# Routed experts: a small table for the first four blocks, and row loads that wait by a loaded value

**Profiler page.** The page is one execution under the profiler, slowest core; times in us unless marked ns, Lnnn a source line. Parts: engine busy times, 40 slices in busy tenths (PEclk is TensorE's granted clock), DMA queues, the critical chain, the costliest instruction groups (busy, mean ns, idle before and its releaser), DMA issues. The chain is left out here.

```text
span 1385.8 us, 33121 instructions
## 1 busy us (share of the span) xinstructions
PE 1311.8 (95%) x10531; PEld 1039.6 (75%) x10532; DVE 814.2 (59%) x1708; ACT 776.1 (56%) x3019; POOL 560.5 (40%) x678
## 2 busy tenths in 40 slices
PE   6999999999999869999999999998299999999997
PEld 5998888988889747777777777776166666667665
DVE  5645555445554557888898888886333433443443
ACT  6767677676676537777777777776022222222221
POOL 1556554544545122323444444445413333333333
PEclk9999999999999989999999999999589999999999
DMA  7143333433223253442333433335896555655655
GB/s 274 48 158 127 123 114 106 132 102 114 91 98 121 76 182 131 160 145 99 130 129 116 141 126 129 130 108 178 285 299 111 99 102 104 101 101 103 105 98 79
DMA packets 82636, 179.22 MB, mean 129 GB/s; under 512 B 11184, under 2 KB 12720, under 8 KB 81968
## 3 DMA queue, kind: packets, MB, share of 16 engines
q1 hardware_dynamic: 49760, 98.60, 21.2%
q0 software_dynamic: 23024, 60.86, 19.3%
q10 hardware_dynamic: 9808, 19.21, 5.0%
HBM read 93.93 MB, written 89.49 MB: 132 GB/s over the span
## 5 line engine op out<-in xcount | busy, mean ns | idle before, releaser
L1590 POOL DMA_INDIRECT out<-d_y,d_idx_out x71 | 110.7, 1559 | 253.7 <-DMA out<-d_y,d_idx_out 168.0
L1010 ACT ACTIVATE b_probs<-b_bank,b_neg_max 128x128 f32<-128x128 f32 x512 | 181.5, 399 | 31.2 <-DVE b_neg_max L1128 31.2
L255 ACT ACTIVATE a_probs<-a_bank,a_neg_max 128x64 f32<-128x64 f32 x512 | 152.7, 407 | 77.6 <-DVE a_neg_max L351 77.6
L1699 PE MATMUL d_bank<-halves,d_xg_T_hi 128*128 x568 | 186.1, 409 | 2.4 <-DVE d_xg_T_lo L1637 2.4
L429 PE MATMUL a_bank<-a_x_hi,wqkv_hi 128*128 128x256 f32 x512 | 146.6, 286 | 12.7 <-DVE wqkv_lo L303 10.2
L429 PE MATMUL a_bank<-a_x_hi,wqkv_lo 128*128 128x256 f32 x512 | 146.4, 286 | 0.0
L429 PE MATMUL a_bank<-a_x_lo,wqkv_hi 128*128 128x256 f32 x512 | 146.1, 285 | 0.0
L1641 DVE TENSOR_TENSOR d_hidden<-d_gate,d_bank 128x256 f32<-128x256 f32 x71 | 29.9, 421 | 189.5 <-ACT d_gate L1540 189.5
L898 POOL TENSOR_TENSOR b_rstd<-b_var,b_minus_half 128x1 f32<-128x1 f32 x64 | 35.8, 560 | 258.8 <-DVE b_var L1087 217.1
L255 ACT ACTIVATION_READ_ACCUMULATOR a_probs<-a_bank,a_neg_max 128x1 f32 x512 | 138.6, 301 | 0.0
L248 ACT ACTIVATE a_k_blk<-a_bank,a_bqk_sb 32x256 f32<-32x256 f32 x256 | 119.3, 466 | 33.4 <-PE a_bank L429 30.2
(11 more groups left out here) (205 smaller groups left out, 3451.1 us busy)
## 6 DMA issues: line engine op xcount, KB each, us to landing
r_xrows<-xs_dram ACTq DMA_DIRECT2D x67, 260.5 KB, 2.7
halves<-halves_dram SPq DMA_DIRECT2D x16, 1024.0 KB, 10.8
a_x_raw<-x_pairs SPq DMA_DIRECT2D x16, 512.0 KB, 4.1
weights_arena<-w POOLq DMA_DIRECT2D x32, 256.0 KB, 3.3
h_dram<-h_out SPq DMA_DIRECT2D x32, 256.0 KB, 2.0
h1b_dram<-h1b_out SPq DMA_DIRECT2D x32, 256.0 KB, 4.1
halves_dram<-chunk_hi POOLq DMA_DIRECT2D x32, 256.0 KB, 2.3
halves_dram<-chunk_lo POOLq DMA_DIRECT2D x32, 256.0 KB, 2.9
```

The lines of the kernel that those rows point to most:

```text
L255: last = nc.scalar.activation(probs[a][:, h, :], bank[2 * a + i][:, (h % 8) * SEG:(h % 8 + 1) * SEG], ACT.Exp, bias=neg_max[a][:, h:h + 1] ...
L1010: last = nc.scalar.activation(probs[:, g, j, :], bank[g][:, j * P:(j + 1) * P], ACT.Exp, bias=neg_max[:, h:h + 1], accum_out=sums[:, h:h + 1])
L1590: pool.indirect_dma_start(out_dram, bass.IndirectOffsetOnAxis(idx_out[slot][:, 0:1], 0), y[par][:], None, compute_op=ALU.add).then_inc(add ...
L1699: last = nc.tensor.matmul(bank[2 + par][:], x[:, kt], w, start=n == 0, stop=n == 3 * KT - 1)
```

**Starting point.**

| what | value |
|---|---|
| time, median of three runs | 1386.77 us (1386.61 to 1387.41) |
| time of the profiled execution | 1387.3 us |
| its span | 1385.8 us |
| TensorE busy | 1311.8 us (95% of the span) |
| VectorE busy | 814.2 us (59%) |
| ScalarE busy | 776.1 us (56%) |
| GpSimd busy | 560.5 us (40%) |
| last product of the causal attention's router ranks | 983.92 us |
| first transposition of the routed stage | 1003.43 us |

**Task.**

```python
h = _L0_tok_ref(x, ...)                                 # keeps every other position: 32 x 128 x 512
h = h + _L0_attn_ref(_layernorm(h), ...)
h = h + _L0_ffn_ref(_layernorm(h), ...)

def _L0_ffn_ref(x, router_w, w1, w2, w3):
    logits = xf @ router_w.T                            # [4096, 8]
    topk_vals, topk_idx = jax.lax.top_k(logits, 2)
    topk_weights = jax.nn.softmax(topk_vals, axis=-1)
    gate = silu(einsum('nd,edf->enf', xf, w1))
    value = einsum('nd,edf->enf', xf, w2)
    expert_out = einsum('enf,efd->end', gate * value, w3)
    out = sum(expert_out[topk_idx, tok] * topk_weights[..., None], axis=1)
```

**Change tried.** VectorE keeps, from `base` as it stands after chunk 7's choice has begun, that is with the rows of chunks 0 to 6, the distance between neighbouring experts' fill marks. After chunk 8 it works out for the first four blocks alone, in tables of 4 x 8, where the rows begin, which expert they belong to, and a number that is 1 when chunks 0 to 6 alone fill the block and 2 otherwise. Only then come the tables of 71 blocks. GpSimd raises a semaphore `rows_landed` to 1 when the scatters of chunks 0 to 6 have landed, and to 2 when all scatters and the padding have. SyncE reads four addresses and four numbers, and each of its four loads waits for `rows_landed` to reach its own number. Of the eight writes of padding SyncE issues two (three before) and ScalarE six. TensorE reads the first four experts from the small table.

```diff
@@ -973,6 +973,10 @@
                 known_scatter(t)
             rstd(NTILE - 1, var2, rstd2, var2_done, rstd2_done)
             expert_weights(pool, r, small["tok"], 7, ())
+            for j in range(4):
+                pool.wait_ge(r["scattered"][j], 32 * (6 if j == 0 else 7))
+                pool.sem_inc(pool_held, 1)
+            pool.sem_inc(r["rows_landed"], 1)
             for j in range(1, 4):
                 scatter_rows(pool, r, xs_dram, 7, j, None)
 
@@ -1239,6 +1243,10 @@
             iteration(31, True, True, True, True, False, second=6)
             iteration(32, False, True, True, True, False, ranked=6, weighed=6)
             choose(nc, dve, r, logits, m8, 7)
+            dve.wait_ge(r["ranks_taken"], 7)
+            nc.vector.memset(r["base_gap"][:, NE - 1:], 0.0)
+            nc.vector.tensor_tensor(r["base_gap"][:, :NE - 1], r["base"][:, 1:], r["base"][:, :NE - 1], ALU.subtract)
+            nc.vector.tensor_copy(r["base_0"][:], r["base"][:, 0:1])
             residual_sum(NTILE - 1)
             stats_of_h2(NTILE - 1)
             take_parts(NTILE - 2)
@@ -1465,6 +1473,10 @@
         done, jumps, is_expert = sb("done", EB), sb("jumps", EB), sb("is_expert", EB)
         jumped, rows_at = sb("jumped", [P, NBLOCK]), sb("rows_at", [1, NBLOCK], U32)
         expert_f, expert = sb("expert_f", [P, NBLOCK]), sb("expert", [1, NBLOCK], U32)
+        FIRST = [P, 4, NE]
+        done_4, jumps_4, fills_4 = sb("done_4", FIRST), sb("jumps_4", FIRST), sb("fills_4", FIRST)
+        jumped_4, rows_4, filled_4, left_4, expert_4f = (sb(n, [P, 4]) for n in ("jumped_4", "rows_4", "filled_4", "left_4", "expert_4f"))
+        rows_4at, landed_4, expert_4 = sb("rows_4at", [1, 4], U32), sb("landed_4", [1, 4], U32), sb("expert_4", [1, 4], U32)
         same, others = sb("same", [1, NBLOCK]), sb("others", [1, NBLOCK], U32)
 
         idx_out = [sb(f"idx_out{i}", [P, 1], U32) for i in range(4)]
@@ -1493,21 +1505,20 @@
         block = ctx.enter_context(nc.Block(no_gpsimd_drain=True))
 
         def write_pads(engine, experts):
-            engine.wait_ge(pads_known, 1)
+            engine.wait_ge(tables_known, 1)
             for e in experts:
                 at = engine.value_load(pads_at[0:1, e:e + 1], min_val=0, max_val=NE * CAP - P)
                 engine.dma_start(xs_dram[bass.ds(at, P), :], pads[2 * P:3 * P, :]).then_inc(r["pads_in"], 16)
 
         @block.sync
         def _(sp):
-            write_pads(sp, range(3))
-            sp.wait_ge(rows_known, 1)
-            at = [sp.value_load(rows_at[0:1, b:b + 1], min_val=0, max_val=NSLOT - P) for b in range(4)]
-            for j in range(4):
-                sp.wait_ge(r["scattered"][j], 32 * (6 if j == 0 else 8 if j == 1 else 9))
-            sp.wait_ge(r["pads_in"], 16 * (2 + SPARE + NE))
-            sp.sem_inc(sp_held, 1)
+            write_pads(sp, range(2))
+            sp.wait_ge(tables_known, 4)
+            at = [sp.value_load(rows_4at[0:1, b:b + 1], min_val=0, max_val=NSLOT - P) for b in range(4)]
+            landed = [sp.value_load(landed_4[0:1, b:b + 1], min_val=1, max_val=2) for b in range(4)]
             for b in range(4):
+                sp.wait_ge(r["rows_landed"], landed[b])
+                sp.sem_inc(sp_held, 1)
                 sp.dma_start(xg[b], xs_dram[bass.ds(at[b], P), :]).then_inc(xg_in[b], 16)
             for e in range(4):
                 sp.wait_ge(halves_in[e], 2 * 16)
@@ -1521,9 +1532,12 @@
 
         @block.scalar
         def _(act):
-            write_pads(act, range(3, NE))
+            write_pads(act, range(2, NE))
 
             def load_block(b, slot):
+                if isinstance(b, int) and b == 4:
+                    act.wait_ge(tables_known, 5)
+                    act.wait_ge(r["rows_landed"], 2)
                 at = act.value_load(rows_at[0:1, bass.ds(b, 1)], min_val=0, max_val=NSLOT - P)
                 act.wait_ge(wsel_done, b - 3)
                 act.sem_inc(sp_held, 1)
@@ -1568,6 +1582,12 @@
             expert_weights(pool, r, tok, 8, ())
             for j in range(2, 4):
                 scatter_rows(pool, r, xs_dram, 8, j, None)
+            for j in range(4):
+                pool.wait_ge(r["scattered"][j], 32 * (6 if j == 0 else 8 if j == 1 else 9))
+                pool.sem_inc(pool_held, 1)
+            pool.wait_ge(r["pads_in"], 16 * (2 + SPARE + NE))
+            pool.sem_inc(pool_held, 1)
+            pool.sem_inc(r["rows_landed"], 1)
             pool.wait_ge(experts_known, 2)
 
             def scatter(b, slot, rolled):
@@ -1621,10 +1641,22 @@
             V.tensor_scalar(jump[:], nblk[:], -float(P), float(CAP), ALU.mult, ALU.add)
             step(V.tensor_tensor(prod[:], up_to[:], nblk[:].unsqueeze(1).to_broadcast([P, NE, NE]), ALU.mult))
             step(V.tensor_reduce(last_b[:], prod[:], AX.X, ALU.add))
+            over_4 = lambda t: t[:].unsqueeze(1).to_broadcast(FIRST)
+            step(V.tensor_tensor(done_4[:], over_4(last_b), col[:, 0:4].unsqueeze(2).to_broadcast(FIRST), ALU.is_le))
+            V.tensor_tensor(fills_4[:], done_4[:], over_4(r["base_gap"]), ALU.mult)
+            step(V.tensor_tensor(jumps_4[:], done_4[:], over_4(jump), ALU.mult))
+            V.tensor_reduce(filled_4[:], fills_4[:], AX.X, ALU.add)
+            step(V.tensor_reduce(jumped_4[:], jumps_4[:], AX.X, ALU.add))
+            V.tensor_tensor(rows_4at[:], jumped_4[0:1, :], block_at[0:1, 0:4], ALU.add).then_inc(tables_known, 1)
+            step(V.tensor_tensor(rows_4[:], jumped_4[:], block_at[:, 0:4], ALU.add))
+            step(V.scalar_tensor_tensor(left_4[:], filled_4[:], r["base_0"][:, 0:1], rows_4[:], ALU.add, ALU.subtract))
+            V.tensor_scalar(landed_4[:], left_4[0:1, :], float(P), 1.0, ALU.is_lt, ALU.add).then_inc(tables_known, 1)
+            step(V.tensor_reduce(expert_4f[:], done_4[:], AX.X, ALU.add))
+            V.tensor_copy(expert_4[:], expert_4f[0:1, :]).then_inc(tables_known, 1)
             step(V.tensor_tensor(done[:], over_b(last_b), over_e(col), ALU.is_le))
             step(V.tensor_tensor(jumps[:], done[:], over_b(jump), ALU.mult))
             step(V.tensor_reduce(jumped[:], jumps[:], AX.X, ALU.add))
-            V.tensor_tensor(rows_at[:], jumped[0:1, :], block_at[0:1, :], ALU.add).then_inc(rows_known, 1)
+            V.tensor_tensor(rows_at[:], jumped[0:1, :], block_at[0:1, :], ALU.add).then_inc(tables_known, 1)
             step(V.tensor_reduce(expert_f[:], done[:], AX.X, ALU.add))
             step(V.tensor_scalar(expert_f[:], expert_f[:], float(NE - 1), None, ALU.min))
             V.tensor_copy(expert[:], expert_f[0:1, :]).then_inc(experts_known, 1)
@@ -1685,6 +1717,8 @@
                 last.then_inc(xg_T_full, 1)
 
             def expert_of(b):
+                if isinstance(b, int) and b < 4:
+                    return pe.value_load(expert_4[0:1, b:b + 1], min_val=0, max_val=NE - 1)
                 return pe.value_load(expert[0:1, bass.ds(b, 1)], min_val=0, max_val=NE - 1)
 
             def up(b, par, e):
```

More of the change, by code:

```diff
@@ L546, in routing_state @@
          "slot_f": sb("slot_f", [P, 4, 2]), "slot_u": sb("slot_u", [P, 4, 2], U32), "slot_own": sb("slot_own", [P, 2, 4, 2], U32), "w_e": sb("w_e", [P, 4, 2, NE]),
-         "xrows": sb("xrows", [P, 9, XROW])}
+         "xrows": sb("xrows", [P, 9, XROW]), "base_gap": sb("base_gap", [P, NE]), "base_0": sb("base_0", [P, 1])}
     for n in ("prepared", "logits_taken", "picked", "gap_done", "chosen_done", "exp_gap_done", "ranked", "slot_steps", "ranks_taken", "w0_done", "weight_steps",
-              "weighed", "xn2_stored", "pads_in"):
+              "weighed", "xn2_stored", "pads_in", "rows_landed"):
         r[n] = ctx.enter_context(nc.semaphore("r_" + n))
@@ L1480, in routed_experts @@
         experts_loaded = sem("experts_loaded")
-        pads_known, rows_known, experts_known, weights_known = (sem(n) for n in ("pads_known", "rows_known", "experts_known", "weights_known"))
+        tables_known, experts_known, weights_known = (sem(n) for n in ("tables_known", "experts_known", "weights_known"))
         pool_held = sp_held = r["held"]
@@ L1615, in _ @@
             dve.wait_ge(r["ranks_taken"], 9)
-            V.tensor_copy(pads_at[:], r["base"][0:1, :]).then_inc(pads_known, 1)
+            V.tensor_copy(pads_at[:], r["base"][0:1, :]).then_inc(tables_known, 1)
             step(V.tensor_tensor(count[:], r["base"][:], slot_base[:], ALU.subtract))
@@ L1676, in _ @@
         def _(pe):
-            pe.wait_ge(experts_known, 1)
+            pe.wait_ge(tables_known, 4)
             def transpose_x(b, slot):
@@ L1733, in _ @@
                 e = iteration(b, b, True, b > 0, True, e)
+            pe.wait_ge(experts_known, 1)
             with pe.Fori(1, TAIL // 4) as u:
```

**Effect.** About level: a run takes 0.17% less time than it did.

The changed kernel takes 1385.12 us, median of 20 runs (1383.30 to 1386.25); the kernel before, on the same chip, 1387.35 us (20 runs, 1385.97 to 1389.63). The ratio is 0.9983, 95% interval 0.9976 to 0.9990: faster, by 2.2 us. On another chip, beside the experiments, it was 1385.43 against 1387.50 us (0.9991, 0.9981 to 1.0000), which by itself is not clear of noise. The forecast was 1382.5 us, so about half of the expected 4.3 us came.

A forecast was written before the change was run, and what follows sets the result against it. The prediction took the routed stage as one TensorE chain to the end: first load at about 995.5, 3.1 us to the product and half a microsecond for traffic gave a start near 999.1, 4.3 us earlier; 1382.5 us, between 1379.0 and 1385.5.

The forecast's parts named there:

- the expected 4.3 us: TensorE's routed stage was to start near 999.1, 4.3 us earlier, moving the end one for one.
- the stated range: The whole kernel's time was predicted at 1382.5 us, between 1379.0 and 1385.5.
- within 0.2%: Outcome band for the whole kernel: time within 0.2% of the kernel before, chance 0.24.
- faster by over 0.2%: Outcome band for the whole kernel: faster than before by over 0.2%, chance 0.70.
- Scatters and padding set the start before, not the table: Before the routed stage: TensorE's 19.32 us idle ends late because loads wait for scatters and padding; addresses were known at 989.80.
- The first four blocks are full early, so all four numbers are 1: SyncE's first four loads: 27 of 32 tiles should fill expert 0's first four blocks, so none waits for all scatters.
- the output scatters hesitate first at the 22nd block: GpSimd's output scatters: 4.12 us idle there against about 3.4 around it, read as expert 0 holding some 21 blocks.
- The table of the first four blocks at 989.5 and SyncE's eight reads from it in 5 to 7 us, first load at about 995.5: Before the first load: about ten small operations at 0.2 us from 987.17, then eight reads at 0.6 to 0.85 us.
- 3.1 us to the product and half a microsecond for shared traffic: First load to TensorE's first product: 3.1 us plus half a microsecond for padding and scatters, so start near 999.1.
- An earlier start moves the end one for one: Routed stage: one chain on TensorE to the end, 27% of the span, so an earlier start moves the end equally.
- The low clock returns as before: TensorE after the idle gap: the low clock should return as before; no size given.

**Why the forecast had the direction right and the size wrong.**

The main cause of the outcome, a gain of 2.2 us in place of 4.3: the first row load was moved out from behind the scatters and the padding, but into the same DMA engines while these still carry them. Times below count from VectorE's conversion of the fill marks (`pads_at`), from which every table of the routed stage starts. The load goes out 4.25 us earlier against that conversion and takes 4.1 us longer: 7.14 us from issue to TensorE's first product instead of 3.07. With the padding (the rows written behind each expert's last row) written behind the loads, and the rest of the change as it is, the same load took 3.10 us and TensorE started 12.17 us after the conversion instead of 17.73; 4.0 us of this are the load, 1.5 us an earlier issue. The DMA engines were 0.98 and 0.93 busy in the two stretches of 6 us up to its landing; in the kernel before they were 0.46 busy in the stretch in which it loaded. By the Trainium skill (DMA: Bandwidth & Descriptors, section "Issuing engines are not separate DMA queues"), transfers started by ScalarE, SyncE or GpSimd interleave on the same 16 DMA engines whichever started them. The trace agrees: beside padding that was issued mostly by ScalarE, SyncE's load takes 4 us longer.

The time lay in the stated range, 0.4 us from its slower end, and the gain of 0.17% in the band "within 0.2%" that had a chance of 0.24, not in the likelier "faster by over 0.2%". The direction came right by luck, as far as the mechanism goes: the forecast had TensorE start 4.3 us earlier, and against the conversion it started 0.2 us later than before on average of two traces each (17.73 and 18.31 us after it, where the kernel before has 17.91 and 17.78). The early issue only made good what the rest of the change cost (below).

Step by step, as the prediction had it:

- *Scatters and padding set the start before, not the table.* Right. Moving the padding behind the loads in the kernel before (together with the later weights) brought its start from 17.9 to 15.4 us after the conversion, and its time from 1387.0 to 1382.6 us.
- *The first four blocks are full early, so all four numbers are 1.* Right: the first load went out 0.15 us after the issue of the last scatter began. But the reading behind it, that the output scatters hesitate first at the 22nd block, was wrong. The kernel before has a longer wait ahead of its second output scatter, 6.84 us, in the chain of scatters that can take back the gain of an earlier start (below):

```profile
1029.29 1.59 POOL L1590 DMA_INDIRECT out<-d_y,d_idx_out  x1 [6.84 <-DMA out<-d_y,d_idx_out]
```

- *The table of the first four blocks at 989.5 and SyncE's eight reads from it in 5 to 7 us, first load at about 995.5.* Right in the sum, issue at 995.69, in part because two misses cancel: the table was ready at 988.46, 1.0 us sooner, the reads took 6.4 us, and 0.7 us went between the last read and the issue, for which the sum had nothing.
- *3.1 us to the product and half a microsecond for shared traffic.* This term failed: 7.1 and 7.0 us in two traces instead of 3.6. Of the surplus over 3.07, 1.8 us went when the first load was sent alone. With the padding behind the loads all of it went (3.10 us), and all but 0.8 us (3.89 us) when the later experts' weights were held back as well. The scatters' lateness is not the reason: in a trace in which the last scatter left 2.4 us sooner than in the change, with the padding as it is there, the load took 6.88 us.
- *Left out of the sum: a wait that the change adds.* The rows are scattered in chunks 0 to 8, and GpSimd now waits for the landing of chunk 6's scatters before it issues chunk 7's. It is 2.18 us of idle time ahead of the first of them, against 0.82 us there in the kernel before, and the last scatter leaves 10.44 us after the conversion instead of 8.95. With all four loads waiting for everything, the changed kernel starts at 19.9 us and takes 1388.6 us; that is 1.6 us over the kernel before beside it, and the early issue then earns 3.7 us.
- *An earlier start moves the end one for one.* The change itself is no test of it, as its start hardly moved. It does not hold in general: with the padding behind the loads TensorE started 5.6 us sooner than in the change and the kernel took 1388.5 us. The first four output scatters wait for one another; in the traffic of 8 MB of later experts' weights they followed at 8.9 us, and ScalarE's loads of the next rows hang on them. With these weights held back as well, the scatters followed at 5.7 us and the time was 1381.9 us, 6.0 us under the kernel before beside it.
- *The low clock returns as before.* Not quite: TensorE's granted clock was 0.50 (1.2 GHz) for 34.1 us around the handover in both traces before and for 30.7 us in both after. First to second transposition took 8.05 us in both traces before, 7.73 and 7.50 in the two after.

The time fell by 2.1 to 2.2 us although the start against the conversion did not move. The spans of two traces each (1385.8 and 1386.5 before, 1384.7 and 1383.7 after) differ by 1.95 us on average, and the pieces are: conversion 0.82 earlier; start 0.17 later against it; first to second block 0.43 shorter, where the low clock ended sooner; second to eighth block 0.25 shorter; from there to the end 0.63 shorter. The last piece is regular. GpSimd's output scatters of the tenth and of the last block in the kernel before, second trace:

```profile
1068.46 1.55 POOL L1590 DMA_INDIRECT out<-d_y,d_idx_out  x1 [3.39 <-DMA out<-d_y,d_idx_out]
...
1381.37 1.57 POOL L1590 DMA_INDIRECT out<-d_y,d_idx_out  x1 [0.99 <-DVE d_y L1653]
```

and of the changed kernel, second trace:

```profile
1066.31 1.55 POOL L1610 DMA_INDIRECT out<-d_y,d_idx_out  x1 [3.38 <-DMA out<-d_y,d_idx_out]
...
1378.60 1.57 POOL L1610 DMA_INDIRECT out<-d_y,d_idx_out  x1 [0.99 <-DVE d_y L1685]
```

312.91 us against 312.29, and the same two numbers in the first traces: 0.62 us over 61 blocks whose instructions the change does not touch. It goes with the program and not with the start or the traffic: all three traces of the kernel before and of its variant have 312.91, and all seven of the change and its variants 312.22 to 312.31. What makes a block 10 ns shorter was not tried. Nor is it settled why the conversion came earlier: over the seven traces of the change and its variants it lay between 984.65 and 987.68 us, on both sides of the 985.5 to 985.9 of the kernel before and its variant, and both have a mean of 985.6, so that piece may be chance. So only 0.6 of the 2.1 us is a regular difference of the two programs, and its cause stays open.

**What to carry to other kernels.**

Before a transfer is moved ahead of a wait, look at the DMA busy share of the stretch into which it moves: here a load that left 4 us sooner into full engines landed when it had before. The remedy is then what shares the engines; here bulk writes that nobody needs soon, put behind the urgent loads together with the weights that come late, took 4.4 us off the kernel before without any of the change. With the change they made 6.0 us, where the change alone had made 2.2. Neither part did it alone on top of the change: the padding moved by itself cost 3 us, the weights by themselves gave nothing clear of noise. And when a start is pulled forward, follow the next serial chain behind it (here scatters that wait for each other's landing), since it may take the gain back.

**What the runs showed of the hardware.**

- Reads of one value from SBUF into a register of SyncE, eight in a row, did not overlap: from the start of one to the start of the next it took 0.55 us at best and 1.43 us at worst, 6.4 us in all (the changed kernel's first trace). The instruction itself, which the trace calls TENSOR_LOAD, took 0.26 to 0.29 us five times and 0.86 to 1.13 us three times. The Trainium skill (DMA: Bandwidth & Descriptors, section "Latency and other measured facts") gives a floor of about 600 ns for a `tensor_load`; the trace does not agree, as the five short ones lie at under half of that.
- Output scatters with addition that wait for each other followed after 5.7 us with the DMA engines 0.52 to 0.62 busy, and after 8.9 us where 1 MB weight loads were under way and kept the engines full (1.05 and 1.06 in the two stretches up to the third scatter).
- The steady part of a loop differed by 10 ns a block, 312.91 us against 312.22 to 312.31 us over 61 blocks in three and seven traces, between programs whose loop bodies have the same instructions.
